# All four row strips of the attention scores issued in one group, with the step's engine orders laid out around them

**Trace summary.** One profiled execution on the slowest core, in us unless ns is written; L12 is line 12 of the kernel. 1 busy time (PEld: TensorE's weight loads), 2 busy tenths in 40 slices (PEclk: granted clock), 3 DMA queues, 4 the chain that ended last, 5 costly groups with the idle time before them and its releaser, 6 DMA issues.

```text
span 1039.3 us, 23407 instructions
## 1 busy us (share of the span) xinstructions
PE 962.0 (93%) x6926; PEld 752.5 (72%) x6927; DVE 555.2 (53%) x1418; ACT 568.9 (55%) x2254; POOL 444.3 (43%) x823
## 2 busy tenths in 40 slices
PE   6999998898899899999999999989769999999995
PEld 5788777555777577777777777754558888888884
DVE  3778897673454488888777888967001100111111
ACT  5778777301222378677778788761224443544442
POOL 4433336540331657677455333385143223243232
PEclk9999999898999899999999999999889999999998
DMA  7522131161575211111003200023364224342321
GB/s 221 169 72 71 59 115 51 57 229 60 178 231 188 62 37 42 38 40 31 2 2 116 80 10 15 14 93 119 88 195 116 39 31 95 71 118 44 111 41 26
DMA packets 70198, 87.70 MB, mean 84 GB/s; under 512 B 12804, under 2 KB 61132, under 8 KB 70124
## 3 DMA queue, kind: packets, MB, share of 16 engines
q0 software_dynamic: 17744, 41.20, 14.7%
q1 hardware_dynamic: 44064, 37.67, 12.2%
q10 hardware_dynamic: 8316, 7.91, 2.4%
HBM read 51.39 MB, written 36.66 MB: 85 GB/s over the span
## 4 chain that ended last, share of the span: by engine, by line
PE 68%; DVE 9%; ACT 7%; issue 6%; POOL 6%; DMA 4%; POOLq 0%; ACTq 0%; DVEq 0%; SPq 0%
PE bank L1918 12%; PE bank L1927 11%; PE bank L1628 6%; PE bank L1642 6%; ACT Pr L865 5%; PE bank L1672 4%; PE bank L1605 4%; PE bank L1613 4%; PE bank L1656 3%; POOL xg_d L712 3%; PE bank L1598 2%; PE bank L1872 2%; PE bank L1852 2%; PE bank L1833 2%; PE bank L1876 2%
## 5 line engine op out<-in xcount | busy, mean ns | idle before, releaser
L865 ACT ACTIVATE Pr<-bank,negm 128x128 f32<-128x128 f32 x768 | 274.6, 385 | 44.5 <-DVE negm L1053 40.2
L865 ACT ACTIVATION_READ_ACCUMULATOR Pr<-bank,negm 128x1 f32 x768 | 171.5, 223 | 0.0
L1918 PE MATMUL bank<-room,w 128*128 128x256 f32 (+1 forms) x672 | 156.2, 361 | 13.2 <-issue 10.0
L1539 DVE TENSOR_TENSOR room<-bank,b_cur 128x512 f32<-128x512 f32 x21 | 14.5, 692 | 262.9 <-PE bank L1927 242.7
L1918 PEld LDWEIGHTS bank<-room,w 128*128 128x128 f32 x672 | 122.4, 194 | 31.5 <-issue 11.6
L1053 DVE TENSOR_REDUCE negm<-bank 128x4 f32<-128x512 f32 x192 | 131.0, 684 | 26.3 <-PE bank L1628 12.2
L1060 DVE COPY PT<-bank 128x512 f32<-128x512 f32 x192 | 130.3, 679 | 15.8 <-PE bank L1642 7.8
L1642 PE MATMUL bank<-ident,Pr 128*128 128x128 f32 x768 | 114.9, 278 | 11.0 <-ACT Pr L865 10.9
L1628 PE MATMUL bank<-room,Qt 32*128 32x256 f32 x768 | 108.8, 400 | 2.6 <-DVE PT L1060 2.5
L570 POOL TENSOR_TENSOR note<-eps 128x1 f32<-128x1 f32 x92 | 20.0, 218 | 212.8 <-DVE room L1544 148.1
L1642 PEld LDWEIGHTS bank<-ident,Pr 128*128 128x128 f32 x768 | 89.3, 142 | 29.4 <-ACT Pr L865 17.2
(11 more groups left out here) (275 smaller groups left out, 1806.4 us busy)
## 6 DMA issues: line engine op xcount, KB each, us to landing
w<-in_L_ffn_e_w POOLq DMA_DIRECT2D x16, 1024.0 KB, 7.8
yg_d<-zeros SPq DMA_DIRECT2D x32, 256.0 KB, 2.5
XL<-xg_d SPq DMA_DIRECT2D x23, 256.0 KB, 3.7
room<-xg_d SPq DMA_DIRECT2D x22, 265.0 KB, 2.8
yg_d<-XL ACTq DMA_DIRECT2D x22, 256.0 KB, 3.7
ctx<-in_ctx SPq DMA_DIRECT2D x32, 128.0 KB, 2.1
xg_d<-zeros SPq DMA_DIRECT2D x8, 265.0 KB, 4.9
xg_d<-zeros SPq DMA_DIRECT2D x8, 256.0 KB, 3.9
```

The source lines that it names most:

```text
L865: i = act.activation(Pr[g % 2][:, j, :], ps_S[g][:, P * j:P * j + P], ACT.Exp, bias=negm[g][:, j:j + 1], accum_out=sums[p][:, h:h + 1])
L1918: m = pe.matmul(ps_h[f % 4][:, 0:n], w1[p][:, c, P * f:P * f + P], xgT[:, c, 0:n], start=(c == 0), stop=(c == DC - 1))
```

**Timings so far.**

| what | value |
|---|---|
| median of three runs | 1036.45 us (1034.61 to 1041.3) |
| profiled execution, its own time | 1040.94 us |
| span of its profile | 1039.3 us |
| busy: TensorE / VectorE / ScalarE / GpSimd | 93% / 53% / 55% / 43% |
| score products in the trace, first to last start | 15.5 to 688.2 us, with the first FFN between |
| step of layer 2 (score groups at 630.70 and 641.66 us) | 10.96 us |

**Reference program.**

```python
def attention(q, k, v, wq, bq, wk, bk, wv, bv, wo, bo, causal):
    qh, kh, vh = heads(q @ wq.T + bq), heads(k @ wk.T + bk), heads(v @ wv.T + bv)
    scores = einsum('bthd,bshd->bhts', qh, kh) / sqrt(16)      # 128 x 128 for each of 16 heads
    if causal:
        scores = where(tril(ones), scores, -inf)
    attn = einsum('bhts,bshd->bthd', softmax(scores), vh)
    return attn @ wo.T + bo

x = x + attention(norm(x), ctx, ctx, ...)     # layer 0
x = x + moe_ffn_0(norm(x))                    # 16 experts, 2 a token, and a shared one
x = x + attention(norm(x), ctx, ctx, ...)     # layer 1
x = x + block(x)                              # layer 2 (causal), then 8 experts, 2 a token
```

**Patch.** The scores of all four groups are issued together at the start of a step, the second half of the width behind the first, each half behind its own part of the spread keys. In layer 2 the masks are written ahead of the scores. Transposes of all four groups belong to their own step; the next scores wait until all four have been copied out (`s_PT`, `NG * t`). The token transposes are made one step further ahead. The orders of ScalarE, VectorE and GpSimd within a step are changed with it.

```diff
             def spread_keys(t, p):                                  # GpSimd
-                pool.wait_ge(s_Ke, t + 1)
                 wait(pool, s_S, NG * (t - 1))
                 for c in range(DC):
+                    pool.wait_ge(s_Ke, DC * t + c + 1)
                     pool.tensor_tensor(Kbd[p][:, c, :, :],
...
                 def step(b, p):                                     # ScalarE
                     if before:
-                        exponents(t - 1, 3, q)
-                    if following is not None:
-                        tokens_out(following, t + 1, q)
-                    if for_ffn:
-                        ffn_tokens_out(phase, b - 4, p)
+                        reciprocals_out(t - 1, q)
                     exponents(t, 0, p)
-                    if following is not None:
-                        keys_out(following, t + 1, q)
...
                     exponents(t, 1, p)
-                    if before:
-                        reciprocals_out(t - 1, q)
+                    if for_ffn:
+                        ffn_tokens_out(phase, b - 4, p)
                     exponents(t, 2, p)
+                    exponents(t, 3, p)
                     if following is not None:
+                        keys_out(following, t + 1, q, t if before else 0)
                         queries_out(following, t + 1, q)
+                    if second is not None:
+                        tokens_out(second, t + 2, p)
                     if for_ffn:
                         keep_tokens(phase, b - 4, p)
...
                     # VectorE, the new order
+                    probs_out(t - 1, 3); reciprocals(t - 1, q); repeat_reciprocals(t - 1, q)
+                    normalise2(before3, at(b, -3), q)
+                    maxima(t, 0); maxima(t, 1)
+                    add_outputs(b + 2, p, k)                        # layer 1's input
+                    maxima(t, 2); stats_of(x, bx, p); heads_out(t - 1, q)
+                    maxima(t, 3); moments_of(p)
+                    probs_out(t, 0); dve.bn_stats(stats2[p][:, :], x2[:, bx2, :])
+                    residual(stream[before], t - 1, at(b, -1))
+                    probs_out(t, 1); dve.bn_aggr(mv2[p][:, :], stats2[p][:, :])
+                    normalise(x, t + 2, bx, p); values_out(following, t + 1, q)
+                    probs_out(t, 2); logits_out(phase, b - 4, p)
...
-            def scores(layer, t, half, p):                          # TensorE
-                groups = range(2 * half, 2 * half + 2)
-                if half == 0:
-                    pe.wait_ge(s_Kbd, DC * t + DC)
-                    pe.wait_ge(s_Qe, t + 1)
-                wait(pe, s_PT, NG * (t - 1) + 2 * half + 2)
+            def scores(layer, t, p):
+                if layer == 2:
+                    for g in range(NG):
+                        wait(pe, s_PT, NG * (t - 1) + g + 1)
+                        pe.matmul(ps_S[g][:, :].rearrange("p (h k) -> p h k", h=HG), ident_b[:, :],
+                                  causal[:, :].unsqueeze(1).broadcast_to([P, HG, P]), start=True, stop=False,
+                                  skip_group_check=True)
+                pe.wait_ge(s_Qe, t + 1)
+                wait(pe, s_PT, NG * t)
                 for c in range(DC):
-                    for g in groups:
+                    pe.wait_ge(s_Kbd, DC * t + c + 1)
+                    for g in range(NG):
                         rows = slice(RG * g, RG * g + RG)
                         i = pe.matmul(ps_S[g][:, BT * c:BT * c + BT], Qt[p][rows, c, :],
                                       Kbd[p][rows, c, :, :].rearrange("p h k -> p (h k)"), ...)
...
                 def step(b, p, k):                                  # TensorE
-                    if before is not None:
-                        turn_probs(t - 1, 2)
-                    if following is not None:
-                        tokens(following, t + 1, q, k)
-                    scores(layer, t, 0, p)
-                    if for_ffn:
-                        turn_ffn(phase, b - 4, p, t - 1, t + 1)
+                    scores(layer, t, p)
                     if before is not None:
-                        turn_probs(t - 1, 3)
+                        spread_reciprocals(t - 1, q, t + 1, NB * phase + b - 4 if read else 0)
+                        weigh_values(t - 1, 1, q)
                     if following is not None:
                         keys(following, t + 1, q, t - 1 if before is not None else t0)
                     if for_ffn:
-                        logits(phase, b - 4, p)
-                    scores(layer, t, 1, p)
+                        turn_ffn(phase, b - 4, p, t, t + 1)
+                    if following is not None:
+                        queries(following, t + 1, q)
+                    turn_probs(t, 0)
                     if before is not None:
-                        weigh_values(t - 1, 1, q)
-                        spread_reciprocals(t - 1, q, t + 1, NB * phase + b - 3 if for_ffn else 0)
-                    turn_probs(t, 0)
+                        output(before, t - 1, q)
                     turn_probs(t, 1)
-                    queries(following, t + 1, q)
-                    values(following, t + 1, q, t if before is not None else t0)
+                    if following is not None:
+                        values(following, t + 1, q, t if before is not None else t0, NB * phase + b - 3 if for_ffn else 0)
+                    turn_probs(t, 2)
                     weigh_values(t, 0, p)
-                    if before is not None:
-                        output(before, t - 1, q, t + 2 if following is not None else t + 1)
+                    if for_ffn:
+                        logits(phase, b - 4, p, ps_F, t + 2 if following is not None else t + 1)
+                    turn_probs(t, 3)
+                    if second is not None:
+                        tokens(second, t + 2, p, k)
```

More of the change, by code:

```diff
@@ L652, in step @@
                         rstd2_of(t0 + b - 3, q)
+                    if ended == 1:
+                        normalise2(at(b, -3), q)
+                    if layer == 1 and neighbour(layer, b, 3) == 1:
+                        fetch_outputs(b + 3, q, k)
                     if neighbour(layer, b, 2) is not None:
                         rstd_of(t0 + b + 2, p)
-                    if layer == 1 and neighbour(layer, b, 3) == 1:
-                        fetch_outputs(b + 3, q, k)
                     pool.wait_ge(s_xn, t0 + b + 1)
@@ L661, in step @@
                         keep_turned(b - 4, p)
-                    if ended == 1:
-                        normalise2(at(b, -3), q)
                     if neighbour(layer, b, 1) is not None:
@@ L839, in affine_out, with keys_out @@
                 return i
-            def keys_out(layer, t, p):
+            def keys_out(layer, t, p, outputs):
                 act.wait_ge(s_K, t + 1)
                 wait(act, s_Kbd, DC * (t - 1))
+                wait(act, s_res, outputs)
                 for c in range(DC):
-                    i = act.activation(Kt[p][:, c, :], ps_B[:, P * c:P * c + P], ACT.Identity,
-                                       bias=vec[:, 4 * layer + 2 + c:4 * layer + 3 + c])
-                i.then_inc(s_Ke, 1)
+                    act.activation(Kt[p][:, c, :], ps_B[:, P * c:P * c + P], ACT.Identity,
+                                       bias=vec[:, 4 * layer + 2 + c:4 * layer + 3 + c]).then_inc(s_Ke, 1)
             def queries_out(layer, t, p):
@@ L900, in step @@
                     before = neighbour(layer, b, -1) is not None
-                    following = neighbour(layer, b, 1)
+                    following, second = neighbour(layer, b, 1), neighbour(layer, b, 2)
                     for_ffn = layer != 1 and neighbour(layer, b, -4) == layer
                     if before:
-                        exponents(t - 1, 3, q)
-                    if following is not None:
-                        tokens_out(following, t + 1, q)
-                    if for_ffn:
-                        ffn_tokens_out(phase, b - 4, p)
+                        reciprocals_out(t - 1, q)
                     exponents(t, 0, p)
-                    if following is not None:
-                        keys_out(following, t + 1, q)
                     if layer != 1 and isinstance(b, int) and b == ROUTE_A:
@@ L927, in attention @@
                         weight_out(2)
-                    keys_out(layer, t0, 0)
+                    keys_out(layer, t0, 0, 0)
                     queries_out(layer, t0, 0)
@@ L931, in attention @@
                         weight_out(3)
+                    tokens_out(layer, t0 + 1, 1)
                 for b in range(FIRST):
@@ L939, in attention @@
                 if layer != 1:
-                    exponents(t0 + NB - 1, 3, 1)
                     route_exp(phase, 1)
@@ L1311, in step @@
                     following, second = (neighbour(layer, b, i) for i in range(1, 3))
+                    if before is not None:
```

(118 more changed lines are left out.)

**Outcome.** Slower: a run takes 2.2% more time than it did.

The changed kernel is slower: 1059.28 us (median of 4 runs, 1053.15 to 1064.22) against 1035.59 us for the kernel before beside it. The ratio is 1.0218, with a 95% interval of 1.0162 to 1.0274. The profiled execution took 1064.22 us, its span 1062.6 us. TensorE is busy for 88% of it (93% before).

A forecast was written before the change was run, and what follows sets the result against it. TensorE sets the attention layers' 10.35 us step; relieved to about 9.3 us, it leaves a serial ring of about 9.4 us, taken as 9.6. Savings 32 x 0.75 + 16 x 0.6 = 34 us give 1003 us, range 986 to 1027.

The forecast's parts named there:

- 0.6 us less in layer 2: Layer 2, where the causal masks stay on TensorE: each of 16 steps 0.6 us shorter than before.
- four strips would overlap no better than two: Score products on TensorE: first maximum waits 2.1 us, 48 steps at +0.25 us give 1048 us; slower by over 1%: 0.08.
- The evidence offered for the overlap: TensorE: 16 narrow value-product passes on four strips take 0.57 us, so 16 score passes take about 1.1 instead of 2.12 us.
- VectorE's work: VectorE's work within a step, 0.84 x 10.35 = 8.7 us, inside the serial ring and in a fixed order.
- The ring of dependences that the prediction drew: Scores 1.06, maximum 0.68, exponents 5.52, token copy and last transposes some 0.4 each, copy 0.7, handovers 0.1 each: about 9.4 us.

**Why the prediction was wrong.**

The prediction was 1003 us, 34 us faster, from a step of 9.6 us in layers 0 and 1 and 0.6 us less in layer 2. Measured were 1059.28 us, a ratio of 1.0218.

- **What held.** All four strips of scores issued together overlap: 16 passes took 1.15 us where two groups of 8 had taken 1.13 us each, and the scores' busy time on TensorE fell from 108.8 to 56.0 us. That four strips would overlap no better than two, which was named as the strongest way to a slower kernel, did not happen. The evidence offered for the overlap was thinner than it looked: it was taken from the value products, which split TensorE by columns (`128*32` in the trace), while the scores split it by rows (`32*128`).
- **The step that failed, and the main cause of the loss.** The prediction counted VectorE's work (8.7 us a step "in a fixed order") and put what the operations in that order wait for at nothing. The change puts the FFN normalisation of an older block at the head of VectorE's step, ahead of the maxima. In the steps of blocks 14 and 15 of layers 0 and 2 GpSimd issues four or six scatters of routed tokens, 1.27 us apart, before it makes the reciprocal deviation that this normalisation reads. VectorE then stands for 5.7, 7.5, 5.1 and 7.8 us, 26.1 us in all, with the maxima, the exponents and TensorE behind it. With this operation alone put back behind the maxima the kernel took 1035.05 us (0.9972 of the kernel before); with the deviation made ahead of the scatters, and VectorE's order left as the change has it, 1037.86 us (0.9998); and with the operation alone moved to the head in the kernel before, 1056.58 us (1.016). TensorE's clock is not a rival for this loss: the mean granted clock was 0.9645 in the four runs of the changed kernel and 0.9651 in the ten with the operation put back. Putting it back also took 4.7 us off the first 12 steps of layer 0 and 4.2 us off those of layer 2, where its waits at the head were up to 2.9 us each. The new order stood in the diff, and the trace of the kernel before showed that the operation waited 10.8 us for GpSimd, there at a place where it did little harm. The Trainium skill ("Trainium Architecture — The Big Picture", Inside one NeuronCore) says that each engine has its own instruction stream and that engines meet only through semaphores; the trace agrees: the operation in block 15 of layer 0 started only when GpSimd's deviation was there, 7.53 us after VectorE was free. Nothing behind it on VectorE ran in that time.
- **The gain that was left was mis-sized as well.** Without that wait at the head the kernel is 0.3% faster, not 3.3%. In the profiles of the kernel before and of the changed kernel with the operation put back, the first 12 steps of layer 0 gained 0.49 us each where 0.75 us had been forecast, and those of layer 2 gained 0.23 us where 0.6 us had been. The ring of dependences that the prediction drew (scores, maximum, exponents, transposes, copy, next scores) was right, but summed to 9.4 us and taken as 9.6 us a step, where a step of layer 0 that carries FFN work measured 10.07 us (the steps beside it 9.85 and 9.88 us). The terms that were too small in it are the way from the last exponents to the last transposes, 0.52 us where 0.1 us had been set, because the FFN logits stand ahead of them on TensorE, and from there to the last copy, 0.94 us where some 0.5 us had been set. That ScalarE's part of the ring holds the step was tested in layers 0 and 2: one more ScalarE copy in it, 0.29 us, made their steps 0.3 us longer, while the kernel before did not notice the same copy.
- **Two terms that the sum did not have.** The forecast gave the three steps from block 12 to block 15 the same gain as all others. They hold the routing choices on VectorE, and with the operation put back they took 41.7 us in layer 0 and 37.5 us in layer 2, against 36.2 and 35.0 us before: 8.0 us lost. And the mean granted clock of TensorE was 0.9651 in ten runs with the operation put back, against 0.9758 in 25 runs of the kernel before. Among those ten the two at 0.970 and 0.972 took 1030.1 and 1031.3 us, and the four at 0.959 to 0.963 took 1037.5 to 1039.9 us. A line through the ten gives 7.2 us for each 0.01, so the lower clock went with some 8 us, an estimate; what lowered it was not tried.
- **Layer 1** gained 8.7 us over its 16 steps where 12 us were forecast. The extra copy cost nothing there, so ScalarE does not set its step; VectorE was busy for 86% of it. The chain of waits of the profile runs there from the scores through VectorE (maxima, the additions to the layer's input, statistics, the heads' output) to the output product on TensorE and down TensorE's list; that this sets the step was not tested.
- **Left open.** Part of the 8.0 us in the routing steps is the same wait at its old place: with the deviation made ahead of the scatters instead, these steps took 38.3 and 35.9 us. The change also moved the pieces of the routing work; their place was not tried by itself, nor were the two repairs together.

**What to carry to other kernels.**

When the order of an engine's list is changed, ask of every operation that moves towards the head what it waits for, on which engine, and in the worst step rather than in the usual one: an engine that runs in order passes the lateness of its side work on to its main chain. A steady loop can be faster while a few special steps (here four of 48, with scatters on GpSimd) cost more than the loop gains, so look at those steps by themselves. And when the busiest engine is relieved, sum the ring of dependences that is left by start-to-start times from a trace, since the handovers, and the side work queued ahead of a link, can be as large as the work saved.

**What the runs showed of the hardware.**

Two halves of 8 passes on two strips each, issued one right behind the other, took 1.26 us; apart, with other products between, each took 1.13 us. So most of what issuing the strips together saves was already there for products of different strips that merely follow each other.

Around the long wait in layer 0 the granted clock of TensorE was 0.73 in the changed kernel and 0.85 at the same block of the kernel before (start:end us, length, busy us of PE, PEld, DVE, ACT, POOL, each with its count; then granted clock, DMA share, GB/s):

```profile
183.00:196.00 13.00, 4.54 (x43) 3.42 (x44) 4.76 (x10) 4.03 (x22) 7.32 (x10) 0.73 0.17 61
```

```profile
174.30:186.00 11.70, 9.24 (x79) 6.59 (x79) 9.05 (x21) 7.16 (x36) 9.29 (x13) 0.85 0.25 86
```

In the changed kernel TensorE had been idle for 8.46 us there. From 193.90 to 196.00 us, right behind the wait, the granted clock was 0.50, the lower of its two levels (1.2 and 2.4 GHz), and the four transposes there took 1.11 us where 0.60 to 0.64 us is usual.
